# Audio tower on eight cores: keys and queries on 64x64 quadrants, split first loads, the last expert pair in token halves, and new orders

## Chip, cores and metric

The kernel runs on all 8 NeuronCores of one Trainium2 chip (two dies of four cores), each with its share of the batch; the cores do not talk to each other. The time is the device time of the slowest core in microseconds (us). Before the change the median of three runs was 193.19 us (192.66 to 193.46).

## What is computed

x is (64, 256, 64): 64 sequences of 256 steps with 64 channels. One core has 8 sequences. Three stages follow one another, each with a residual on the last two:

```python
# 1 window attention (WIN = 9), 248 tokens come out of 256
key = x_win @ W_key; qry = x_ctr @ W_qry                 # 64 x 64 each
score = tanh(qry[:, :, None] + key + b) @ v              # 9 scores a token
h = sum(x_win * softmax(score))
# 2 attention, 8 heads of 64 channels, over layernorm(h)
q, k, val = n @ WQ, n @ WK, n @ WV
h = h + softmax(q k^T / sqrt(8)) val @ Wout + bout
# 3 mixture of 8 experts (64 -> 256 -> 64), the two best of a gate, over layernorm(h)
h = h + sum_e combine[e] * (relu(n @ W1[e] + b1[e]) @ W2[e] + b2[e])
```

All is float32 but some helper matmuls.

## The kernel before

A core's 8 sequences are 4 **pairs** (p = 0 to 3) of two batches b. A pair's columns lie channels by time: the table `xt{p}` has batch 0's 64 channels on partitions 0 to 63 and batch 1's on 64 to 127. Most matmuls contract over 64 channels of one batch or one head, on half of the array's rows, and two such run together, each with a PSUM bank of its own.

Every engine has one list of steps written out by hand, at the end of its block, and does them strictly in that order: TensorE from line 1180, ScalarE from 560, VectorE from 854, GpSimd at 393, SyncE's transfers at 349. Each step `(name, p)` waits on semaphores: `filled[step]` says that TensorE has written a PSUM bank, `drained[step]` that it has been read. `PE_ORDER` (from line 42) lists TensorE's steps with the PSUM bank of each; `BANKS` says how many banks a step has. `free()` waits for the drain of whoever had those banks last.

**The start.** `load(eng, n)` (line 281) sends one group of columns of a constant table, 128 rows: group 0 (`kq_w` 256 columns, `xt0` 256, `tok` 4) on SyncE's queue, group 1 (`xt1`, `tmap`, `ident`) on ScalarE's. SyncE goes on with the attention maps (384 KB), group 2 (`xt2`, `xt3`), group 3 (constants and `x0`), Wout, group 4, and the experts' weights. TensorE's `keep_warm(n, products)` (line 875) issues filler products whose result nobody reads. `keys_queries(p)` (line 1110) does two matmuls over all 128 partitions: its weights are block diagonal, W_key twice on the diagonal and W_qry twice, and keys and queries land side by side in one bank:

```python
for k in range(2):
    last = mm(bank_of("kq", p)[:, LENGTH * k:LENGTH * k + LENGTH], kq_w[:, k, :], cst(f"xt{p}"), ...)
```

ScalarE's `keys_queries` (line 509) copies the bank. VectorE adds query and key for nine window lines (`first_sums` in three parts for pair 0, `sums(1)`), GpSimd does pairs 2 and 3 (`sums`, line 384), which wait until the scores of two pairs earlier are filled. ScalarE takes the tanh (`window_tanh`, line 517; three parts for pair 0), TensorE the scores (`window_scores`, line 1042), ScalarE copies them, TensorE turns them, VectorE subtracts the maximum (`softmax_shift`), ScalarE takes exp, VectorE normalises (`softmax_norm`, line 759), and TensorE spreads the weights into a band matrix and sums the window (`window_weights`, `window_spread`, `window_sum`). Beside it the attention's weight products are set up (`set_up_maps`, `set_up_products`).

**The middle.** Per pair: norm 1, two grams, eight row maxima (TensorE, then VectorE's `row_max`), eight scores with exp, four `attend_sum`, the inverse of the denominators (`invert` on VectorE, `inverses` on TensorE, `normalise`), `project`, norm 2, gate, eight `layer1` with relu on ScalarE, four `layer2` (one for each two experts), `expert_out` on ScalarE, `expert_rows` (turned back, two calls a pair), `weigh` on VectorE (times the gate's weights) and `expert_sum` on GpSimd. The order interleaves pairs.

**The tail.** For the last pair `experts_of` (line 218) makes three calls of `expert_rows` and `weigh`: experts 0 to 3, 4 and 5, 6 and 7, and VectorE does `expert_sum`. `weigh` (line 710) multiplies PSUM by `comb` from `gate_weights` (line 842); `expert_sum` adds the two parities, then to the residual in `res(p)`. `store(p)` (line 341) sends 124 KB of output per pair.

Of the kernel before, what the change touches and what calls it, by code (L numbers as in the profile page):

```python
# [42 lines left out]
    ("warm", 0, 0), ("kq", 0, 0), ("kq", 1, 1), ("maps", 0, 2), ("kq", 2, 0), ("sc", 0, 1), ("kq", 3, 4),  # L43
    ("scn", 0, 5), ("warm", 1, 5), ("sc", 1, 5), ("et", 0, 6), ("scn", 1, 7), ("rp", 0, 6), ("products", 0, 0),
# [48 lines left out]


TABLE, LOADS = {}, [0]
for _group in ((("kq_w", 4 * C), ("xt0", LENGTH), ("tok", 4)),
               (("xt1", LENGTH), ("tmap", 2 * C), ("ident", 128)),
               (("xt2", LENGTH), ("xt3", LENGTH)),
               (("centre", C), ("spread", 256), ("band", 128), ("lower", 64), ("rankmax", 8), ("pick", 16),
# [1214 lines left out]
```

## Time and profile before

| | |
|---|---|
| three runs | 193.46, 193.19, 192.66 us; median 193.19 |
| the profiled execution | 193.67 us |
| its span on core 1, the slowest core | 191.9 us |
| spans of the eight cores | 188.3 to 191.9 us |
| TensorE matmul busy, core 1 | 176.5 us, 92% of the span |
| VectorE / ScalarE / GpSimd busy | 116.9 (61%) / 115.7 (60%) / 37.8 us (20%) |
| chain of waits, by engine | TensorE 83%, VectorE 8%, DMA 3%, ScalarE 3% |
| read from HBM | 3.70 MB |

The profile is one execution. PE is TensorE's matmuls, PEld its weight loads, DVE VectorE, ACT ScalarE, POOL GpSimd, SP SyncE; a q behind the name is the engine's queue of instructions that are not counted as busy, DMA issues above all. L1116 is line 1116. A row of the form `out<-in 128x256` tells tiles and shapes, and `<-` in brackets tells what ended the wait before. An fp32 matmul is recorded as two instructions. The span runs from the first to the last instruction; 1.8 us of the execution's time lie around it.

### The profile page before, as it was taken

How to read it: one execution, taken by the hardware profiler on the slowest of the kernel's cores; microseconds unless marked ns; L12 is line 12 of the kernel's file. 1: busy time of each engine (PE TensorE's matmuls, PEld its weight loads, DVE VectorE, ACT ScalarE, POOL GpSimd, SP SyncE). 2: the span in 40 equal slices, each digit the busy share in tenths (PEclk: the TensorE clock that was granted, in tenths of full speed). 3: DMA queues.
4: the chain of work that ended last, by engine and by line, in shares of the span. 5: the costliest groups of instructions: out<-in, count | busy, mean ns of one | idle time of the engine just before them, and what ended most of it. 6: DMA issues, size and time to landing. Idle time of an engine off the chain costs nothing.

```text
span 191.9 us, 3733 instructions; the slowest of 8 cores (188.3 to 191.9 us)
## 1 busy us (share of the span) xinstructions
PE 176.5 (92%) x1549; PEld 87.8 (46%) x1549; DVE 116.9 (61%) x191; ACT 115.7 (60%) x167; POOL 37.8 (20%) x54
## 2 busy tenths in 40 slices
PE   3598789899999999999999999999999999999960
PEld 0485665354435445454344434534454555353420
DVE  5096757988916998581493543683148436825592
ACT  3177547865958772489784256985384297492720
POOL 3008962000010002200000020230023125603430
PEclk9999999999999999999999999999999999999995
DMA  5892000000000000000000000000000000000000
GB/s 132 232 317 93 3 0 5 0 5 2 2 2 7 2 3 0 0 5 5 0 0 0 3 3 3 3 0 0 0 3 5 26 2 3 5 22 2 3 26 26
DMA packets 2649, 4.57 MB, mean 24 GB/s; under 512 B 856, under 2 KB 1480, under 8 KB 2632
## 3 DMA queue, kind: packets, MB, share of 16 engines
q1 hardware_dynamic: 2488, 4.07, 7.0%
q10 hardware_dynamic: 144, 0.26, 0.7%
q8 instruction: 12, 0.20, 0.4%
q14 instruction: 5, 0.04, 0.1%
HBM read 3.70 MB, written 0.51 MB: 22 GB/s over the span
## 4 chain that ended last, share of the span: by engine, by line
PE 83%; DVE 8%; DMA 3%; ACT 3%; issue 1%; ACTq 0%; DVEq 0%
PE psum L949 14%; PE psum L1013 14%; PE psum L938 14%; PE psum L1001 12%; PE psum L977 4%; PE psum L1038 4%; PE psum L913 4%; DMA table<-in_table 3%; PE psum L1116 3%; PE psum L961 2%; PE psum L1137 2%; PE psum L1090 2%; PE psum L1050 2%; DVE yw L718 1%; PE psum L891 1%
## 5 line engine op out<-in xcount | busy, mean ns | idle before, releaser
L745 DVE TENSOR_REDUCE mx<-psum 128x4 f32<-128x992 f32 x32 | 36.9, 1185 | 12.5 <-PE psum L977 12.1
L403 ACT ACTIVATE hid<-psum 128x992 f32<-128x992 f32 x32 | 30.8, 1004 | 8.5 <-PE psum L938 5.5
L419 ACT ACTIVATE prob<-psum 124x992 f32<-124x992 f32 x32 | 31.0, 1004 | 5.6 <-PE psum L949 5.2
L949 PE MATMUL psum<-g,nst 64*124 64x496 f32 x128 | 31.7, 590 | 0.0
L938 PE MATMUL psum<-n2st,w1g 64*128 64x496 f32 x128 | 30.6, 593 | 0.0
L1013 PE MATMUL psum<-prob,nn 124*64 124x496 f32 x128 | 29.0, 584 | 0.0
L1001 PE MATMUL psum<-hid,w 128*64 128x496 f32 x128 | 28.4, 583 | 0.0
L370 POOL TENSOR_TENSOR stat<-stat,power 124x4 f32<-124x4 f32 x8 | 8.2, 1026 | 102.2 <-DVE stat L675 102.2
L412 ACT ACTIVATE yt<-psum,biases 128x496 f32<-128x496 f32 x16 | 10.6, 673 | 15.6 <-PE psum L1001 15.6
L427 ACT ACTIVATE ut<-psum 128x496 f32<-128x496 f32 x16 | 9.1, 581 | 12.5 <-PE psum L1013 12.4
L938 PEld LDWEIGHTS psum<-n2st,w1g 64*128 64x128 f32 x128 | 11.0, 187 | 9.2 <-issue 5.8
L1001 PEld LDWEIGHTS psum<-hid,w 128*64 128x64 f32 x128 | 8.6, 136 | 14.2 <-issue 13.3
L1013 PEld LDWEIGHTS psum<-prob,nn 124*64 124x64 f32 x128 | 8.4, 136 | 13.8 <-issue 11.4
L705 DVE TENSOR_TENSOR utn<-psum,ut 128x992 f32<-128x992 f32 x8 | 9.3, 1189 | 7.8 <-PE psum L1137 7.7
L949 PEld LDWEIGHTS psum<-g,nst 64*124 64x124 f32 x128 | 10.6, 182 | 7.0 <-issue 4.2
L376 POOL TENSOR_TENSOR yw<-yw 124x512 f32<-124x512 f32 x6 | 7.9, 1314 | 29.2 <-DVE yw L718 29.2
L718 DVE TENSOR_TENSOR yw<-psum,comb 124x1024 f32<-124x1024 f32 (+1 forms) x9 | 9.9, 1105 | 6.0 <-PE psum L913 5.9
L307 POOL TENSOR_TENSOR tanh<-kq 128x261 f32<-128x261 f32 x18 | 11.0, 653 | 13.1 <-PE psum L1050 13.1
L977 PE MATMUL psum<-nst,g 64*128 64x248 bf16 x128 | 11.9, 271 | 0.8 <-ACT g L506 0.7
L977 PEld LDWEIGHTS psum<-nst,g 64*128 64x128 bf16 x128 | 5.6, 95 | 13.7 <-issue 7.7
L526 ACT ACTIVATE tanh<-tanh,table 128x756 f32<-128x756 f32 (+1 forms) x6 | 9.2, 1554 | 1.0 <-DVE tanh L307 1.0
L1116 PE MATMUL psum<-table 128*128 128x256 f32 x16 | 5.9, 523 | 2.8 <-DMA table<-in_table 2.8
(115 smaller groups left out, 213.2 us busy)
## 6 DMA issues: line engine op xcount, KB each, us to landing
w1g<-in_experts SPq DMA_DIRECT2D x1, 516.0 KB, 9.0
hid<-in_last SPq DMA_DIRECT2D x1, 516.0 KB, 9.5
w<-in_W2T SPq DMA_DIRECT2D x1, 512.0 KB, 10.6
out<-table SPq DMA_DIRECT2D x4, 124.0 KB
table<-in_table SPq DMA_DIRECT2D x1, 396.0 KB, 8.5
prob<-in_maps SPq DMA_DIRECT2D x1, 384.0 KB, 6.5
table<-in_table SPq DMA_DIRECT2D x1, 384.0 KB, 10.3
table<-in_table SPq DMA_DIRECT2D x1, 258.0 KB, 6.1
```

The lines of the kernel that those rows point to most:

```text
L307: return engine.tensor_tensor(steps_of(to, [SKEWED + 1, n], [WIN, SPAN], [1, WIN]), steps_of(query, [1, n], [WIN, SPAN], [1, WIN]), steps_ ...
L403: nc.scalar.activation(hid[:, e, :, :], banks_of(f"l1_{e}", p)[:, :, 0:PAIR], ACT.Relu).then_inc(drained[f"l1_{e}"], 1)
L412: nc.scalar.activation(yt[:, ep, :], bank_of(f"l2_{ep}", p)[:, 0:PAIR], ACT.Identity, bias=b2[:, ep:ep + 1]).then_inc(drained[f"l2_{ep}"], 1)
L419: nc.scalar.activation(prob[0:HALF, prob_slot(p, i), :].rearrange("p (k n) -> p k n", k=2), banks_of(f"s{i}", p)[0:HALF, :, 0:PAIR], ACT.E ...
L718: V.tensor_tensor(yw[:, pp % 2, :, 0:n].rearrange("p par ep q c -> p par (ep q) c"), banks_of("yn", 2 * p + pp)[0:HALF, :, 0:4 * n * C].re ...
L745: V.tensor_reduce(to[:, :, :, b], banks_of(f"mx{i}", p)[:, :, 0:PAIR].rearrange("p r (k s) -> p r k s", k=2), AX.X, ALU.max).then_inc(drai ...
L938: last = mm(banks_of(f"l1_{e}", p)[:, c, 0:PAIR], w1[rows, e, :], tokens(n2st[rows, p % 2]), start=True, stop=True)
L949: last = mm(banks_of(f"s{i}", p)[0:HALF, par, 0:PAIR], nst[rows, p % 2, b, tt, 0:HALF], g[rows, p % 2, four, :, b * TOKENS:(b + 1) * TOKEN ...
L977: last = mm(banks_of(f"mx{i}", p)[:, par, TOKENS * k:TOKENS * k + TOKENS], hi_half(g[rows, p % 2, four, k, at:at + 128]), keys, start=True ...
L1001: last = mm(bank_of(f"l2_{ep}", p)[64 * par:64 * par + 64, 0:PAIR], w2[:, 2 * e + c, :], hid[:, e, c, :], start=(c == 0), stop=(c == 1))
L1013: last = mm(bank_of(f"av{i}", p)[64 * par:64 * par + 64, 0:PAIR], nn[0:HALF, p % 2, 2 * b + tt, 0:C], prob[0:HALF, prob_slot(p, 2 * i + tt ...
L1116: last = mm(bank_of("kq", p)[:, LENGTH * k:LENGTH * k + LENGTH], kq_w[:, k, :], cst(f"xt{p}"), start=True, stop=True)
```

## The change

1. **Keys and queries.** Four matmuls of 64 rows by 64 columns in place of two of 128 by 128. `kq_w` shrinks to [W_key, W_qry] (128 columns) and stands on both row halves. The queries read a second copy of x, `xs{p}`, with the two batches swapped, so that the four matmuls are on four different quadrants. Keys go to one bank and queries to a second (`BANKS["kq"]` is 2).
2. **Loads.** Group 0 is now `kq_w`, `tok`, `xs0` (388 columns, ScalarE's queue), group 1 `xt0` (256 columns, SyncE's). Group 2 is `xt1`, `xs1` (SyncE), group 3 `tmap`, `ident` (ScalarE), group 4 `xt2`, `xs2`, `xt3`, `xs3`.
3. **The last expert pair.** `layer2(3, 3)` computes batch 0's 248 tokens only; a new step `l2_4` computes batch 1's, `last_expert_out` drains it, and `expert_rows`, `weigh`, `expert_sum` and the store of pair 3 come in two halves.
4. **Orders.** All five lists and `PE_ORDER` are new. Named by the prediction: ScalarE copies pair 1's keys and queries ahead of the first tanh and does tanh(3) ahead of `window_out(1)`; VectorE's `set_up_maps` comes before `softmax_shift(0)`, `weigh(0, 1)` before `invert(2)`, and `gate_weights(3)` before `weigh(2, 1)`; the fillers are 4, 1, 1, 6, 1 and 1 products in place of 4 and 9.

```diff
-    "hn": 2, "kq": 1, ...
+    "hn": 2, "kq": 2, ... "l2_4": 1, ...
-for _group in ((("kq_w", 4 * C), ("xt0", LENGTH), ("tok", 4)),
-               (("xt1", LENGTH), ("tmap", 2 * C), ("ident", 128)),
-               (("xt2", LENGTH), ("xt3", LENGTH)),
+for _group in ((("kq_w", 2 * C), ("tok", 4), ("xs0", LENGTH)),
+               (("xt0", LENGTH),),
+               (("xt1", LENGTH), ("xs1", LENGTH)),
+               (("tmap", 2 * C), ("ident", 128)),
+               (("xt2", LENGTH), ("xs2", LENGTH), ("xt3", LENGTH), ("xs3", LENGTH)),
-            return ((0, 1), (2,), (3,))[pp] if p == LAST else (2 * pp, 2 * pp + 1)
+            return ((0, 1), (2,), (3,), (3,))[pp] if p == LAST else (2 * pp, 2 * pp + 1)
+        def quarters_of(p, pp):
+            return slice(2 * pp - 4, 2 * pp - 2) if pp >= 2 else slice(0, 4)
+        def tokens_of(p, ep):
+            return slice(0, TOKENS if p == LAST and ep == EP - 1 else PAIR)
 # TensorE
+            def expert_columns(bank, ep, at):
+                for c in range(2):
+                    for par in range(2):
+                        e = 2 * ep + par
+                        last = mm(bank[64 * par:64 * par + 64, at], w2[:, 2 * e + c, :], hid[:, e, c, at],
+                                  start=(c == 0), stop=(c == 1))
+                return last
+            def last_layer2():
+                free("l2_4", 0)
+                expert_columns(bank_of("l2_4", 0), EP - 1, slice(TOKENS, PAIR)).then_inc(filled["l2_4"], 1)
             def keys_queries(p):
-                for k in range(2):
-                    last = mm(bank_of("kq", p)[:, LENGTH * k:LENGTH * k + LENGTH], kq_w[:, k, :], cst(f"xt{p}"),
+                for b in range(2):
+                    rows = slice(C * b, C * b + C)
+                    mm(banks_of("kq", p)[rows, 0, 0:LENGTH], kq_w[rows, 0, :], cst(f"xt{p}")[rows, :],
+                       start=True, stop=True)
+                for b in range(2):
+                    rows, to = slice(C * b, C * b + C), slice(C - C * b, 2 * C - C * b)
+                    last = mm(banks_of("kq", p)[to, 1, 0:LENGTH], kq_w[rows, 1, :], cst(f"xs{p}")[rows, :],
                               start=True, stop=True)
 # SyncE
-            load(sp, 0)
+            load(sp, 1)
+            load(sp, 2)
             sp.dma_start(maps_in, io["maps"]).then_inc(maps_loaded, 16)
-            load(sp, 2)
-            load(sp, 3)
+            load(sp, 4)
+            load(sp, 5)
+                    sp.wait_ge(last_summed, b + 1)
+                    sp.dma_start(io["out"][p][:, 2 * b:2 * b + 2], res(p)[:, 2 * b:2 * b + 2]).then_inc(out_stored, 16)
 # ScalarE
-            load(act, 1)
+            load(act, 0)
+            load(act, 3)
-            keys_queries(0); window_tanh(0, 0); keys_queries(1); window_tanh(0, 1); window_tanh(0, 2)
+            keys_queries(0); keys_queries(1); window_tanh(0, 0); window_tanh(0, 1); window_tanh(0, 2)
```

## Rows read from the trace of the kernel before

**Rows 1.** Windows, core 1: us; each engine's busy time (instructions); granted clock, DMA share, GB/s
```profile
32.00:40.00 8.00, 7.14 (x138) 3.85 (x138) 7.97 (x10) 6.58 (x9) 0.31 (x1) 1.00 0.02 4
40.00:179.00 139.00, 139.00 (x1005) 63.73 (x1005) 80.84 (x121) 89.46 (x128) 20.45 (x21) 1.00 0.01 4
```

**Rows 2.** Spans of the cores
```profile
core 1: 191.9 us, clock 0.987
core 2: 188.3 us, clock 0.991
...
core 6: 190.9 us, clock 0.995
```

**Rows 3.** Line 1116 on cores 1, 2, 6: durations; first and last start
```profile
L1116 PE MATMUL psum<-table x16: 379/558/792, 6.9 to 15.8; 128*128 128x256 f32 x16
L1116 PE MATMUL psum<-table x16: 379/444/795, 4.5 to 12.6; 128*128 128x256 f32 x16
...
L1116 PE MATMUL psum<-table x16: 379/558/796, 6.4 to 14.9; 128*128 128x256 f32 x16
```

**Rows 4.** DMA issues: KB, us from issue to landing; 396 KB is load 3
```profile
table<-in_table SPq DMA_DIRECT2D x1, 396.0 KB, 8.5
prob<-in_maps SPq DMA_DIRECT2D x1, 384.0 KB, 6.5
...
table<-in_table SPq DMA_DIRECT2D x1, 258.0 KB, 6.1
```

**Rows 5.** Window of the first data, columns as in rows 1
```profile
2.00:3.00 1.00, 0.80 (x2) 0.29 (x3) 0.84 (x1) 0.45 (x1) 0.15 (x1) 1.00 0.66 119
```

**Rows 6.** Timeline 0 to 24 us: start, us, engine, line, tiles
```profile
6.87 3.78 PE L1116 MATMUL psum<-table 128*128 128x256 f32 x8 [2.83 <-DMA table<-in_table]
9.04 0.60 ACT L514 ACTIVATE kq<-psum 128x512 f32<-128x512 f32 x1 [5.00 <-PE psum L1116]
9.67 5.26 DVE L307 TENSOR_TENSOR tanh<-kq 128x783 f32<-128x783 f32 x4 [2.37 <-ACT kq L514]
...
10.44 2.72 PE L891 MATMUL psum<-table,prob 128*128 128x128 f32 x12
...
11.99 1.73 ACT L526 ACTIVATE tanh<-tanh,table 128x756 f32<-128x756 f32 x2
...
13.00 1.03 PE L1116 MATMUL psum<-table 128*128 128x256 f32 x4
...
13.96 1.20 PE L1050 MATMUL psum<-tanh,vplace 128*32 128x63 f32 x72
...
15.27 9.15 POOL L307 TENSOR_TENSOR tanh<-kq 128x261 f32<-128x261 f32 x15 [13.12 <-PE psum L1050]
```

**Rows 7.** Chain of waits: start, us, what; a gram on its own
```profile
59.97 0.83 PE psum L961 x4
```

**Rows 8.** Chain of waits, first normalisation and tanh(3)
```profile
18.52 0.23 DVE ssum L762
...
34.19 2.08 ACT tanh L526
```

**Rows 9.** Timeline 167 to 192 us, gate weights and tail
```profile
167.82 0.22 DVE L849 TENSOR_TENSOR comb<-rank,gmax 124x32 f32<-124x32 f32 x1
...
179.60 1.23 DVE L718 TENSOR_TENSOR yw<-psum,comb 124x1024 f32<-124x1024 f32 x1 [4.16 <-PE psum L913]
...
180.97 1.27 POOL L376 TENSOR_TENSOR yw<-yw 124x512 f32<-124x512 f32 x1 [2.51 <-DVE yw L718]
...
181.39 0.91 DVE L849 TENSOR_TENSOR comb<-rank,gmax 124x32 f32<-124x32 f32 x1
...
183.60 0.80 DVE L727 TENSOR_TENSOR yw<-yw 124x512 f32<-124x512 f32 x1
...
186.99 0.69 DVE L718 TENSOR_TENSOR yw<-psum,comb 124x512 f32<-124x512 f32 x1
...
188.17 0.43 DVE L733 TENSOR_TENSOR table<-table,yw 124x256 f32<-124x256 f32 x1
```

More of the change, by code:

```diff
@@ L587, in _ @@
+            expert_out(3, 3); last_expert_out()
         @block.vector
@@ new lines, in _ @@
+            norm1(3); row_max(2, 7); row_max(2, 5); gate_scores(0); row_max(2, 6); row_max(2, 4); row_max(3, 2)
+            row_max(3, 1); invert(1); row_max(3, 7); row_max(3, 6); normalise(1, 0); normalise(1, 1); gate_ranks(0)
+            residual(1); row_max(3, 3); row_max(3, 0); row_max(3, 5); row_max(3, 4); variance2(1); norm2(1)
+            gate_weights(0); weigh(0, 0); weigh(0, 1); invert(2); normalise(2, 0); normalise(2, 1); residual(2)
+            gate_scores(1); variance2(2); norm2(2); invert(3); gate_ranks(1); normalise(3, 0); normalise(3, 1)
@@ L1172, in expert_rows @@
                 for n, ep in enumerate(experts_of(p, pp)):
-                    for q in range(4):
+                    for q in range(4)[quarters_of(p, pp)]:
                         for par in range(2):
@@ L1195, in _ @@
-            layer1(0, 7); maxima(2, 1); maxima(2, 0); norm1_cols(3); layer1(0, 1); gate(0); layer1(0, 3); gram(3, 0)
-            layer1(0, 2); layer1(0, 6); score(2, 6); h2_rows(0); gram(3, 1); row_max(3, 3); score(2, 0)
-            layer1(0, 4); row_max(3, 0); layer2(0, 0); score(2, 2); row_max(3, 2); score(2, 4); row_max(3, 1)
-            layer1(0, 5); row_max(3, 5); score(2, 1); row_max(3, 6); score(2, 3); row_max(3, 7); score(2, 5)
-            row_max(3, 4); score(2, 7); attend_sum(2, 1); inverses(1, 1); inverses(1, 0); layer2(0, 2)
@@ new lines, in _ @@
+            score(0, 3); row_max(1, 7); score(0, 7); maxima(0, 0); window_rows(3); row_max(1, 5); score(0, 2)
+            row_max(1, 4); score(0, 6); row_max(1, 3); score(0, 1); row_max(1, 6); score(0, 5); row_max(1, 0)
+            score(0, 4); score(0, 0); row_max(1, 2); h_rows(2); maxima(1, 1); attend_sum(0, 3); attend_sum(0, 1)
+            attend_sum(0, 0); attend_sum(0, 2); row_max(1, 1); score(1, 2); norm1_cols(2); score(1, 3)
+            window_weights(3); score(1, 7); gram(2, 0); gram(2, 1); maxima(1, 0); window_spread(3); inverses(0, 1)
@@ new lines, in _ @@
+            inverses(0, 0); attend_sum(1, 1); score(1, 6); row_max(2, 0); window_sum(3); project(0); score(1, 1)
+            row_max(2, 1); score(1, 0); row_max(2, 3); score(1, 5); row_max(2, 2); score(1, 4); h2_centred(0)
+            h_rows(3); attend_sum(1, 3); attend_sum(1, 0); attend_sum(1, 2); h2_rows(0); norm2_cols(0); maxima(2, 0)
+            row_max(2, 7); norm1_cols(3); layer1(0, 7); layer1(0, 4); layer1(0, 6); gram(3, 0); row_max(2, 5)
+            layer1(0, 0); gate(0); layer1(0, 2); row_max(2, 6); layer1(0, 3); row_max(2, 4); layer1(0, 1)
@@ new lines, in _ @@
+            row_max(3, 2); layer1(0, 5); row_max(3, 1); gram(3, 1); score(2, 4); score(2, 1); row_max(3, 7)
+            row_max(3, 6); maxima(2, 1); layer2(0, 0); inverses(1, 0); inverses(1, 1); layer2(0, 3); layer2(0, 1)
+            project(1); row_max(3, 3); score(2, 0); row_max(3, 0); score(2, 5); row_max(3, 5); score(2, 3)
+            row_max(3, 4); score(2, 2); h2_centred(1); score(2, 7); score(2, 6); maxima(3, 1); maxima(3, 0)
+            layer2(0, 2); attend_sum(2, 3); attend_sum(2, 2); attend_sum(2, 0); attend_sum(2, 1); score(3, 4)
@@ new lines, in _ @@
+            norm2_cols(1); score(3, 1); score(3, 7); score(3, 5); expert_rows(0, 0); score(3, 3); layer1(1, 7)
+            score(3, 6); h2_rows(1); expert_rows(0, 1); score(3, 2); score(3, 0); layer1(1, 0); gate(1)
+            layer1(1, 1); attend_sum(3, 1); inverses(2, 1); inverses(2, 0); attend_sum(3, 0); attend_sum(3, 2)
+            project(2); attend_sum(3, 3); h2_centred(2); layer1(1, 5); layer1(1, 6); layer1(1, 3); layer1(1, 4)
+            layer1(1, 2); norm2_cols(2); layer2(1, 3); layer2(1, 2); inverses(3, 1); inverses(3, 0); layer2(1, 1)
@@ new lines, in _ @@
+            layer2(1, 0); project(3); h2_rows(2); layer1(2, 5); layer1(2, 7); h2_centred(3); layer1(2, 6)
+            layer1(2, 2); layer1(2, 1); layer1(2, 3); gate(2); norm2_cols(3); layer1(2, 4); expert_rows(1, 0)
+            layer1(2, 0); layer1(3, 3); expert_rows(1, 1); layer2(2, 3); layer2(2, 1); layer2(2, 2); layer2(2, 0)
+            layer1(3, 0); h2_rows(3); layer1(3, 1); gate(3); layer1(3, 7); layer1(3, 4); layer1(3, 2)
+            expert_rows(2, 0); layer2(3, 0); layer2(3, 1); layer1(3, 5); expert_rows(2, 1); layer1(3, 6)
@@ L1215, in constants @@
+            expert_rows(3, 0); layer2(3, 2); layer2(3, 3); expert_rows(3, 1); last_layer2(); expert_rows(3, 2)
+            expert_rows(3, 3)
 def constants():
@@ L1301, in table_of @@
             put(f"xt{p}", columns[core, p].transpose(0, 2, 1))
+            put(f"xs{p}", columns[core, p, ::-1].transpose(0, 2, 1))
             put(f"x{p}", rows[core, p].transpose(2, 0, 1, 3))
```

201 lines of the change are left out of this document (89 added, 112 removed), and 62 rows, old and new, of tables (BANKS, PE_ORDER).

## The prediction
> **What bounds the kernel now.** I read the windows of core 1 first, because the time is that of the slowest core and core 1 is it. From 40 to 179 us TensorE has no idle time at all, while VectorE is busy 58% and ScalarE 64% of it; from 32 to 40 us TensorE loses 0.86 us and VectorE is busy all the time [rows 1]. So there are three stages: a chain of waits up to some 40 us, a stage of pure matmul time in which only a stall could cost, and a tail. The spans of all cores come next, beside the start of the first keys-and-queries matmul on each of them (its line is executed by all four pairs, and "first start" is that of pair 0): core 2 starts at 4.5 and spans 188.3, core 6 at 6.4 and 190.9, core 1 at 6.9 and 191.9 [rows 2, 3]. The differences are 183.8, 184.5 and 185.0: the landing of the first load passes into the time almost one to one. That is the strongest thing the profile says, for it means that a microsecond gained at the start is not swallowed later. Last I read the timeline of the first 20 us, and of the last 12 us, where the chain has left TensorE: VectorE works without a pause from 179.6 to 188.6 [rows 8, 9].
>
> **First loads.** Before, two loads of 258 and 256 KB go out at 0.74 us and pair 0 needs the first, which lands 6.1 us later, at 6.84; from 2 to 3 us 119 GB/s move, well under half of what a busy stretch moves, so the bytes begin at some 2.3 [rows 4, 5]. After, pair 0 needs 388 columns on ScalarE's queue (388 x 4 B x 128 = 194 KB) and 256 columns on SyncE's (128 KB): 322 KB where 514 KB were in flight together. If the time after the first byte goes by bytes, (6.84 - 2.3) x 322/514 = 2.84 and the pair is there at 5.15; if it goes by the number of rows or by what other cores do, nothing is gained (both loads still have 128 rows, and core 2 had the same bytes 2.4 us earlier [rows 3]). I take 5.6, nearer to the bytes, with 5.15 and 6.84 as ends: gain 1.25 (0 to 1.7). Pair 1's load is now 256 KB behind these and ScalarE's second 128 KB: 706 KB in all. Before, 898 KB (with the maps) were there at 1.21 + 6.5 = 7.7 [rows 4], so between 514 KB at 6.84 and 898 at 7.7 it lies at 7.3. The maps (1,090 KB) come at about 8.6, the load for pairs 2 and 3, doubled to 512 KB (1,602 KB), at about 10.7, since load 3 had 1,550 KB there at 2.1 + 8.5 = 10.6 [rows 4]. The constants behind it, some 450 KB later than before, come at 12.5; their first reader, the spread behind the first normalisation, runs after 18, so they cost nothing.
>
> **Keys and queries.** One pair is four records (two fp32 matmuls, each recorded twice): 8 in 3.78 us at first, 0.47 each, and 4 in 1.03 from 13 us on, 0.26 each [rows 6]; 256 columns twice are 0.43 us at 1.2 GHz and 0.21 at 2.4. After, a pair is eight records on 64x64 quadrants. The trace has no such tile. It does have two row halves side by side: a gram's four records of 496 columns take 0.83 us, the time of two [rows 7], and the scores' 72 records of 63 columns on four column strips take 1.2 [rows 6] where one after another would take 1.9. If all four quadrants run side by side, a pair costs two records, 0.95 early and 0.5 late; if none do, eight, 3.8 and 2.1. I take the low end, since both directions of splitting are shown, and keep 3.8 as the other. Saved: 0.95 per pair early.
>
> **The path to the first scores.** TensorE: pair 0 from 5.6 to 6.55; ScalarE's copy takes 0.60 [rows 6], to 7.2. Pair 1 from 7.3 to 8.25, its copy to 8.95. The new order puts that copy ahead of the first tanh, so ScalarE stands for pair 1's load: the three tanh (0.92 each) run from 8.95 to 11.7, where before they ended at 13.7 [rows 6]. VectorE doesn't hold them up: its four sums take 5.26, by their elements 2.65 for the first three [rows 6], so from 7.25 these end at 9.9 and pair 1's at 12.5. What is queued behind the tanh on ScalarE is pair 2's copy, which is not due before 12. TensorE meanwhile runs one filler, the maps (2.7 [rows 6], from 8.7 to 11.4) and pair 2 (0.5 to 0.95), so the scores start at 12.15 instead of 13.96: 1.8 us earlier. If the clock is still low there they take up to 0.8 longer.
>
> **Behind the first scores.** VectorE's sums of pair 1 end at 12.5 and the map copies, now ahead of the shift, at 14.5, as they wait for ScalarE's copy of the query maps at 13.5; the shift ends at 15.0; the exp stands behind tanh(1) until 16.25; the normalisation starts at 16.3 instead of 18.52 [rows 8]. GpSimd's sums start with the first scores' end, at 13.4 instead of 15.27, and end 1.9 earlier [rows 6]. ScalarE's tanh(3) is moved ahead of the first norm's columns and there waits for GpSimd until 24.4; window_out(1) and norm1_cols(0) are queued behind it, to 27.7, still before their old end. So 2.2 us by the first normalisation. The old tanh(3), 2.08 us on the chain at 34.19 [rows 8], is gone from the place where TensorE lost 0.86 of 8 us [rows 1]; but VectorE was busy 7.97 of those 8, so I count 0.3 more (0 to 0.8). The rest of the quadrants' saving lies beside these waits. **Start: 2.5 us (0.3 to 3.6).**
>
> **The middle.** The same matmuls in another order. Nothing is to be won where TensorE never idles, and the order may cost. I looked at the moves that put a wait ahead of a critical tile: weigh(0,1), 1.2 us, now precedes invert(2), which TensorE needs for inverses(2); it is hidden while TensorE has scores ahead of them, and costs its 1.2 if not. I take 0 (0.3 gained to 3 lost).
>
> **The tail.** Count from the end of expert_rows(2,1) at 179.5. Before: weigh(2,1), then gate_weights(3), whose last step takes 0.91 us where it takes 0.22 elsewhere, ending with GpSimd's sum (180.97 + 1.27 = 182.24) [rows 9]; the last sum ends at 188.6, 9.1 us after the count began. After, gate_weights(3) runs earlier. TensorE: layer1 to 1.05, rows to 1.7, layer2 of the third pair to 3.4, first token half of the fourth to 4.25, rows to 4.75, second half to 5.6, last rows 5.85 and 6.35. VectorE: weigh(2,1) to 1.35, weigh(3,0) 1.75 to 3.0, its three sums to 4.7, weigh(3,1) 4.8 to 5.5, two sums to 6.4. The last pair was 0.69 + 2 x 0.43 [rows 9]. By the slope between 1,024 and 512 elements (1.23 to 0.69: 1.04 ns each) a half's weigh takes 0.43 and a sum 0.29: 2 x 0.43 + 4 x 0.29 with gaps is 2.15. End 8.55: gain 0.55. Two stores in place of one cost nothing while their issues are shorter than the two sums between them. GpSimd's three operations for pair 2 now fall on VectorE's three sums of weigh(3,0) instead of on gate_weights; the sum of 512 elements already took 0.80 beside one [rows 9], against about 0.69 by the slope. I charge 0.25: **tail 0.3 (-0.4 to 0.7).**
>
> The Trainium skill (SBUF — State Buffer, section on the two sides of SBUF) calls the port pair that VectorE and GpSimd share an exclusive lock: the later operation waits for the whole of the earlier. The 0.91 us step agrees. By it the three sums would each wait for what is left of a GpSimd operation of 0.7, up to 0.5 in all, and the tail would give 0.05.
>
> **Sum.** 193.67 (the profiled execution: span 191.9 and 1.8 around it) - 2.5 - 0.3 = 190.9. It lies 0.5 above the median of the runs, 193.19, so the same gain from there is 190.4.
>
> **Rivals.**
> (1) Slower: the quadrants do not run side by side. Every split by rows in this kernel writes two different banks; the new code lets both row halves write one bank, on different partitions. With k us for a pair early and 0.54 k late, the scores start at 5.6 + 2k + 0.5 + 2.7 + 0.54 k once k is so long that no load is waited for; against 14.0 now and with the tail's 0.3 that is a loss from k = 2.2 on. The first quadrant, then the second beside the third, then the fourth give k = 3 x 0.95 = 2.8 and a start 1.9 later than now: with the tail 194.8; all in turn, 3.8, give 197.4. For it: no row shows such a tile. Against: the partitions are disjoint, and the scores' column strips share a bank now.
> The Trainium skill (TensorEngine Tiling (Array Packing), Gotcha 1) says that different row tiles cannot access the same PSUM bank at once; that is this rival, in its milder form.
> (2) The quadrants run two at a time, k = 1.9 as now: scores at 13.6, 0.4 earlier, with 0.3 from tanh(3)'s place and 0.3 from the tail 192.2.
> (3) The first loads land no earlier, and only quadrants and orders gain: 190.4 + 1.0 = 191.5. For it: same bytes, 2.4 us apart between cores.
> (4) The middle stalls: two buffers late by one ScalarE or VectorE tile each (1.0 to 1.2 us) give 192.7, with a third 194. For it: 139 us without slack. Against: VectorE and ScalarE have 40% free there.
>
> **Chances.** Forecast 0.52 (own range 189.2 to 191.5), (1) 0.09, (2) 0.09, (3) 0.15, (4) 0.15. A measurement tells 0.5%, 1 us, from no change: faster is below 192.2. Forecast and (3) give 0.65 of it, (2) 0.05, (4) 0.03: 0.73. Same, 192.2 to 194.2: 0.15 (half of (2), most of (4)). Slower: 0.12, (1) and the end of (4). The range 188.9 to 193.6 leaves out (1) and a little on each side.
>
> **What would show it.** Eight records of keys and queries in about 1 us early; first scores near 12.2 on the slowest core; spread of starts between cores smaller; TensorE without idle time to the tail; the step of gate_weights(3) back at 0.22; the last sum 8.3 to 9 us after expert_rows(2,1). I am wrong if pair 0 starts after 6.5, if a pair takes over 2 us, or if the middle shows idle time.

## The result, and the profile after

The changed kernel takes 191.84 us (median of 12 runs, 191.33 to 192.59), the kernel before 193.06 (12 runs, 192.55 to 193.74). The ratio is 0.9941, 95% interval 0.9927 to 0.9955: faster by 1.2 us, where 2.8 was forecast. The sign and the range held; the size of the gain missed. The ratios here and below compare only executions in which neither die lagged behind the other at a lower clock (left out are three of some 220 us in e2 and e5, and five in e3 and e4).

The profiled execution took 191.53 us. Of its spans by core, the longest (cores 2 and 7) and the shortest (core 4):

```profile
core 2: 189.7 us, clock 0.994
...
core 4: 188.6 us, clock 0.992
...
core 7: 189.7 us, clock 0.992
```

They lie 1.1 us apart, where they lay 3.6 apart in the profiled execution of before. That is more than usual: over all executions with recorded spans the cores of the changed kernel lie 1.9 us apart in the mean, those of the kernel before 2.6. The mean span of a core is 189.2 against 189.8, that of the slowest core 190.2 against 191.2. From the profile of core 7, the engines' busy time and three of the DMA issues (the columns of the issues as in [rows 4]):

```profile
PE 175.5 (93%) x1574; PEld 85.8 (45%) x1574; DVE 118.8 (63%) x194; ACT 116.7 (62%) x168; POOL 38.6 (20%) x54
...
table<-in_table SPq DMA_DIRECT2D x1, 512.0 KB, 8.9
...
prob<-in_maps SPq DMA_DIRECT2D x1, 384.0 KB, 7.6
...
table<-in_table SPq DMA_DIRECT2D x1, 256.0 KB, 6.9
```

The 256 KB are pair 1's columns with their swapped copy. The maps, issued at 1.66 us, now take 7.6 us to land, where they took 6.5 [rows 4]. The timeline of core 7 shows what that does; it answers to [rows 6]:

```profile
4.54 0.69 PE L1151 MATMUL psum<-table 64*64 64x256 f32 x2 [0.51 <-DMA table<-in_table]
4.56 0.69 PE L1155 MATMUL psum<-table 64*64 64x256 f32 x2
5.02 0.64 PE L1151 MATMUL psum<-table 64*64 64x256 f32 x2
5.04 0.64 PE L1155 MATMUL psum<-table 64*64 64x256 f32 x2
8.20 0.69 PE L1151 MATMUL psum<-table 64*64 64x256 f32 x2 [2.53 <-DMA table<-in_table]
...
9.27 0.60 PE L906 MATMUL psum<-rden 128*128 128x496 bf16 x1
9.65 2.77 PE L916 MATMUL psum<-table,prob 128*128 128x128 f32 x12
...
9.89 2.55 ACT L546 ACTIVATE tanh<-tanh,table 128x756 f32<-128x756 f32 x3
...
12.36 0.58 PE L1151 MATMUL psum<-table 64*64 64x256 f32 x2
...
13.09 1.20 PE L1084 MATMUL psum<-tanh,vplace 128*32 128x63 f32 x72
...
16.84 0.22 DVE L786 TENSOR_REDUCE ssum<-sexp 63x8 f32<-63x72 f32 x1 [1.12 <-ACT sexp L474]
```

Pair 0's eight quadrant records run from 4.54 to 5.68, all four quadrants side by side. Then TensorE waits 2.53 us for pair 1's load. Everything behind it on TensorE (one filler, the maps, pair 2) is pushed back, and the first scores start at 13.09. The chain of waits names the same load, from 1.21 us for 6.95 us:

```profile
1.21 6.95 DMA table<-in_table
```

On core 2, which spans as long, pair 1 is there at 6.26, and it is the maps' own load that TensorE waits for:

```profile
9.07 2.93 PE L916 MATMUL psum<-table,prob 128*128 128x128 f32 x12 [1.15 <-DMA prob<-in_maps]
```

On both cores the maps take 2.8 to 2.9 us. On all eight it is 2.43 to 2.93 (mean 2.81), where before five of them took 1.50 to 1.75 (mean 1.90). By these durations TensorE is at 1.2 GHz there, though the profile's granted clock stands at 1.00 in this stretch already.

The same two stretches as in [rows 1], on core 7:

```profile
32.00:40.00 8.00, 7.25 (x67) 2.92 (x63) 7.93 (x9) 4.20 (x8) 0.00 (x0) 1.00 0.01 4
40.00:179.00 139.00, 138.92 (x1021) 64.40 (x1021) 82.55 (x124) 91.27 (x129) 20.88 (x21) 1.00 0.01 4
```

VectorE's and GpSimd's timeline of the tail on core 7, which answers to [rows 9]:

```profile
174.65 1.38 DVE L855 TENSOR_TENSOR duel<-beats,table 124x256 f32<-124x256 f32 x1
176.06 1.03 DVE L859 TENSOR_TENSOR beats<-duel 124x256 f32<-124x256 f32 x1
...
178.47 0.21 DVE L873 TENSOR_TENSOR comb<-rank,gmax 124x32 f32<-124x32 f32 x1
178.58 2.35 DVE L741 TENSOR_TENSOR yw<-psum,comb 124x1024 f32<-124x1024 f32 x2
...
179.94 1.27 POOL L388 TENSOR_TENSOR yw<-yw 124x512 f32<-124x512 f32 x1 [2.25 <-DVE yw L741]
180.96 0.80 DVE L751 TENSOR_TENSOR yw<-yw 124x512 f32<-124x512 f32 x1
...
181.29 1.06 POOL L389 TENSOR_TENSOR yw<-yw 124x256 f32<-124x256 f32 x1
181.79 0.84 DVE L753 TENSOR_TENSOR yw<-yw 124x256 f32<-124x256 f32 x1
...
182.42 0.79 POOL L393 TENSOR_TENSOR table<-table,yw 124x256 f32<-124x256 f32 x1
...
182.66 0.83 DVE L757 TENSOR_TENSOR table<-h,yw 124x256 f32<-124x256 f32 x1
183.53 0.69 DVE L741 TENSOR_TENSOR yw<-psum,comb 124x512 f32<-124x512 f32 x1
...
186.68 0.29 DVE L757 TENSOR_TENSOR table<-table,yw 124x128 f32<-124x128 f32 x1
```

The last sum ends at 186.97, and 2.7 us are left to the end of the span. Before, it ended at 188.60 with 3.3 left. These distances are alike on all eight cores: 2.60 to 2.80 and 3.17 to 3.32.

Two cuts of the span, taken on all eight cores of each profiled execution, carry the rest of the argument: the start of the query and key maps on TensorE, and the start of the first window weights (the first read of the normalised scores). Worked out from the timelines, lowest, mean and highest of the cores, in us:

```
kernel                       pair 0's k&q   maps start          window weights(0)    behind it (span - weights)
before                       4.5 5.6  6.9    7.7  9.13 10.4     17.4  18.88  20.9    170.93
changed                      4.0 4.3  4.5    8.6  9.09  9.7     17.8  18.34  19.0    170.84
start alone                  4.0 4.2  4.5    8.3  8.83  9.3     18.4  19.49  20.4    170.84
split alone                  4.4 5.4  6.7    7.9  8.96 10.3     17.3  18.74  20.5    170.57
orders alone, filled         4.7 5.7  6.4    8.4  9.58 10.3     17.7  18.67  19.3    171.22
full width, filled           3.8 4.0  4.2    7.1  7.70  8.1     16.4  16.88  17.2    170.82
... with the heavy loads     4.0 4.5  5.0    8.4  8.96  9.3     17.0  17.95  18.8    170.94
changed, ranks first         4.0 4.2  4.5    8.4  8.94  9.4     17.6  18.12  18.5    170.48
changed, small GpSimd sum    4.0 4.2  4.6    8.5  8.98  9.6     17.5  18.56  19.1    169.98
changed, filled              4.1 4.3  4.7    8.3  8.81  9.3     17.6  18.55  19.5    170.72
full, filled, ranks first    3.9 4.1  4.4    7.6  8.03  8.9     16.8  17.12  17.5    170.48
two quadrants, light loads   4.0 4.0  4.2    7.3  7.71  8.3     16.8  16.97  17.3    170.77
```

What the change does is in its second row. Pair 0 is there 1.35 us earlier in the mean, and the maps start where they did. The slowest core's maps come 0.8 earlier because the cores are closer together. The first scores start even later than before in the mean of the cores (12.55 against 11.84), as the maps ahead of them are slow, and only the new orders behind them bring the window weights 0.54 forward (with the old orders, in the start alone, these come 0.61 later than before).

A third cut shows what the orders do to the middle. From the window weights to the end of expert_rows(2,1) it takes 158.6 us before and in the split alone, and 159.1 in the changed kernel and in every run with the new orders whose clock stays up (159.0 to 159.2, e5 to e12). The orders cost some 0.55 us there. TensorE's idle time in the stretch hardly changes (2.2 us on core 1 before, 2.4 on core 7 after); two of the new filler products, recorded at some 0.4 us each, lie in it. That these are the cost is not tested.

### The profile page after: what moved, and what is told of

Its sections match the earlier page's. It is cut to its first block, busy times and chain, and to the rows that moved or that the text cites. A ratio compares the mean times of both kernels' runs of the same rounds, so it can differ in the third digit from the quotient of the medians.

```text
span 189.7 us, 3796 instructions; the slowest of 8 cores (188.6 to 189.7 us)
## 1 busy us (share of the span) xinstructions
PE 175.5 (93%) x1574; PEld 85.8 (45%) x1574; DVE 118.8 (63%) x194; ACT 116.7 (62%) x168; POOL 38.6 (20%) x54
## 4 chain that ended last, share of the span: by engine, by line
PE 75%; DVE 13%; ACT 5%; DMA 4%; issue 2%; SPq 0%; ACTq 0%; DVEq 0%
PE psum L1047 14%; PE psum L974 14%; PE psum L963 14%; PE psum L1023 11%; DMA table<-in_table 4%; PE psum L1072 4%; PE psum L1002 3%; PE psum L938 3%; DVE yw L741 2%; PE psum L986 2%; ACT tanh L546 2%; PE psum L1124 2%; PE psum L1176 2%; DVE mx L769 2%; DVE sn L795 1%
## 5 line engine op out<-in xcount | busy, mean ns | idle before, releaser
L1023 PE MATMUL psum<-hid,w 128*64 128x496 f32 (+1 forms) x136 | 28.5, 560 | 0.0
L1047 PE MATMUL psum<-prob,nn 124*64 124x496 f32 x128 | 28.0, 581 | 0.0
L741 DVE TENSOR_TENSOR yw<-psum,comb 124x1024 f32<-124x1024 f32 (+2 forms) x10 | 9.9, 1007 | 17.0 <-PE psum L938 17.0
L425 ACT ACTIVATE yt<-psum,biases 128x496 f32<-128x496 f32 (+1 forms) x16 | 10.4, 661 | 14.8 <-PE psum L1023 14.7
L974 PEld LDWEIGHTS psum<-g,nst 64*124 64x124 f32 x128 | 10.1, 182 | 6.5 <-issue 3.2
L526 ACT ACTIVATE g<-psum 128x992 f32<-128x992 f32 x8 | 8.0, 1003 | 3.5 <-PE psum L986 3.5
```

Source lines behind the costliest of these rows:

```text
L425: nc.scalar.activation(yt[:, ep, at], bank_of(f"l2_{ep}", p)[:, at], ACT.Identity, bias=b2[:, ep:ep + 1]).then_inc(drained[f"l2_{ep}"], 1)
L741: V.tensor_tensor(yw[:, min(pp, 2), :, 0:n, qs].rearrange("p par ep q c -> p par (ep q) c"), banks_of("yn", 2 * p + pp)[0:HALF, :, seen_co ...
L974: last = mm(banks_of(f"s{i}", p)[0:HALF, par, 0:PAIR], nst[rows, p % 2, b, tt, 0:HALF], g[rows, p % 2, four, :, b * TOKENS:(b + 1) * TOKEN ...
L1023: last = mm(bank[64 * par:64 * par + 64, at], w2[:, 2 * e + c, :], hid[:, e, c, at], start=(c == 0), stop=(c == 1))
L1047: last = mm(bank_of(f"av{i}", p)[64 * par:64 * par + 64, 0:PAIR], nn[0:HALF, p % 2, 2 * b + tt, 0:C], prob[0:HALF, prob_slot(p, 2 * i + tt ...
```

## The experiments

The runs e1 to e4, e5 to e8 and e9 to e12 were each timed on one chip, another for each four, with the kernel before beside them: 192.89, 193.09 and 193.03 us. Ratios are to it.

### Each part of the change alone (e1 to e3)

**e1, the start alone:** quadrants, swapped copies and the new loads, with the orders and the tail of before.

```diff
-            keys_queries(0): two 128x128 matmuls from xt0
+            keys_queries(0): four 64x64 matmuls from xt0 and xs0
-            load(sp, 0); maps; load(sp, 2); load(sp, 3)   # ScalarE: load 1
+            load(sp, 1); load(sp, 2); maps; load(sp, 4); load(sp, 5)   # ScalarE: loads 0 and 3
```

> The kernel before with only the quadrants, the swapped copies and the new groups of loads; its own orders, one keys-and-queries bank more. Theory (the start's gain is real but smaller than forecast, because pair 1's load and the maps take over as the gate): pair 0 starts at 4.0 to 4.6 us on every core, pair 1 at 7 to 8.2, the first scores some 0.9 us earlier than before on the slowest core, and the time is 0.5 to 0.9 us under the kernel before (192.2 to 192.6). Rival (the start gives all of the 1.2 us measured and the orders and the tail nothing): 191.8. Second rival (the new loads are worth nothing without ScalarE's new order): 193.0.

192.94 us, ratio 0.9993 (0.9976 to 1.0010): nothing, where 0.5 to 0.9 us was expected. The second rival has the time right. On core 0:

```profile
12.24 0.64 PE L1125 MATMUL psum<-table 64*64 64x256 f32 x2
12.80 2.12 PE L1054 MATMUL psum<-tanh,vplace 128*32 128x63 f32 x72
```

The first scores take 2.12 us where the same 72 records take 1.20 in [rows 6]: the records ahead of them are as long as at the low level of TensorE's clock as well, 0.64 us for two; pair 3's, behind them, come down to 0.38. The granted clock is recorded as 1.00 all the while, so this is read from durations alone. My reading, not tested, is that TensorE had little to do between its loads and reaches the scores while still slow. Six of the eight cores have scores of 1.26 to 2.12 us. From the maps to the window weights it takes 10.66 us in the mean, 9.76 before.

**e2, the split alone:** the last expert pair in token halves with two stores, everything else as before.

```diff
-            layer2(3, 3); expert_rows(3, 2)
+            layer2(3, 3); expert_rows(3, 1); last_layer2(); expert_rows(3, 2); expert_rows(3, 3)
-            store(3)
+            store(3, 0); store(3, 1)
```

> The kernel before with only the last expert pair in two token halves and two half stores. Theory (VectorE bounds the tail, so the split adds its 0.5 us there, and what it gives back is the shorter last store): VectorE's last sum 0.5 us later than before, the time from it to the end 0.5 us shorter, together 0 (192.9 to 193.2). Rival (the split gives what the prediction had for it, the last rows come earlier): 192.4 to 192.7.

192.82 us, ratio 0.9993 (0.9972 to 1.0014). On every core the last sum ends 9.31 us after expert_rows(2,1), where it was 9.12, and 2.69 are left behind it, where it was 3.25. So the split costs 0.19 us and the smaller last store gives back 0.56; in the time the 0.36 can't be told from nothing.

**e3, the orders alone:** all new orders, with before's loads, keys and queries and tail.

> The kernel after with the keys and queries, the loads and the last expert pair of the kernel before: only the orders are new. Theory (the orders neither win nor lose in the middle, and in the tail GpSimd's sums now fall on VectorE's three sums of weigh(3,0)): within 0.3 us of the kernel before (192.8 to 193.4). Rival (the orders bring most of the gain by tanh(3)'s place): 192.2 or less. Second rival (they cost, and the start hides it): 193.8.

197.86 us, ratio 1.0216 (1.0158 to 1.0273): slower by 5 us, far outside what the theory and both rivals had. On four cores the granted clock fell: to half until some 36 us on cores 1, 2 and 7, for a shorter time on core 6. Core 1, TensorE's timeline and then the windows (columns as in [rows 1]: length, busy of TensorE, weight loads, VectorE, ScalarE, GpSimd, clock, DMA share, GB/s):

```profile
15.61 1.20 PE L1067 MATMUL psum<-tanh,vplace 128*32 128x63 f32 x72
18.14 0.42 PE L1083 MATMUL psum<-table,sn 63*96 63x63 f32 x4 [1.33 <-DVE sn L784]
```

```profile
16.00:20.00 4.00, 2.40 (x77) 1.88 (x66) 2.87 (x7) 1.39 (x5) 4.00 (x8) 0.99 0.02 6
20.00:28.00 8.00, 8.00 (x114) 6.93 (x112) 3.38 (x9) 3.48 (x7) 5.09 (x8) 0.50 0.01 2
28.00:36.00 8.00, 7.55 (x106) 4.77 (x106) 3.73 (x11) 4.45 (x6) 1.01 (x1) 0.50 0.01 3
```

From some 20 to 36 us the clock stands at 1.2 GHz, and the core spans 195.4. What TensorE did before the fall is in the first two rows: 1.33 us idle behind the second scores, with a few short products around. The four cores whose clock fell had 1.24 to 1.40 us of it; the other four had 0.64 or 0.65, kept the full clock, and span 188.6 to 190.5. All seven executions have such cores, other ones each time: the slowest core's mean clock is 0.945 to 0.966.

### What the start is worth without the quadrants (e4 to e6)

**e4, full width:** the changed kernel, with keys and queries as two full-array matmuls on block-diagonal weights again and no swapped copies. The loads stay split.

```diff
-for _group in ((("kq_w", 2 * C), ("tok", 4), ("xs0", LENGTH)), (("xt0", LENGTH),),
-               (("xt1", LENGTH), ("xs1", LENGTH)), ...
+for _group in ((("kq_w", 4 * C), ("tok", 4)), (("xt0", LENGTH),),
+               (("xt1", LENGTH),), ...
```

> The kernel after with keys and queries over the full array from x alone, no swapped copy: 0.5 MB less to load, pair 0 waits for 261 KB and pair 1 for 128 KB more, but each pair takes 1.9 us early in place of 0.95. Theory (pair 1's load and the maps are the gate of the start, so fewer bytes ahead of them are worth more than the quadrants' 0.9 us): pair 1's matmuls start by 6.5 us, the maps' by 8.5, and the time is 0 to 0.7 us under the kernel after (191.1 to 191.8). Rival (matmul time counts at the start as the prediction had it): 0.9 to 1.8 us over it (192.7 to 193.6).

195.88 us, ratio 1.0136 (1.0093 to 1.0179), against an expected 191.1 to 191.8, but with two kinds of cores:

```profile
core 0: 193.7 us, clock 0.954
...
core 4: 191.5 us, clock 0.967
...
core 7: 187.6 us, clock 0.989
```

Six cores span 187.5 to 188.2, less than any core of the changed kernel's profiled execution; cores 0 and 4 lost the clock, as in e3, and so did others in each of the five further executions. Core 0:

```profile
17.02 0.42 PE L1100 MATMUL psum<-table,sn 63*96 63x63 f32 x4 [1.33 <-DVE sn L795]
```

The gap is the same 1.33 us. It doesn't decide alone: four cores had 1.42 or 1.43 us of it and kept the clock. So the fall is a risk of the gap, not its certain result.

**e5, full width, filled:** e4 with five filler products in that gap.

```diff
-("sc", 1, 6), ("et", 0, 7)
+("sc", 1, 6), ("warm", 6, 4), ("et", 0, 7)
-window_scores(1); window_weights(0)
+window_scores(1); keep_warm(6, 5); window_weights(0)
```

> The changed kernel with keys and queries as full-array products with block-diagonal weights again (no quadrants, no batch-swapped copies), as in the run e4, and five more filler products on TensorE behind the second window scores, where e4 had 1.33 us of idle time before the granted clock went to 0.50. Theory (the quadrants are not what pays, the lighter start is; the clock is what it costs): TensorE stays at full clock on every core, all spans are like e4's undisturbed ones, 187.5 to 188.3 us, and the time is about 189.8, 1.7% under the kernel before. Rival (the quadrants pay by themselves, or the clock falls for another reason than this gap): the clock still falls to 0.50 on some cores from about 18 us on, and the time stays at 194 to 196.

190.10 us, ratio 0.9833 (0.9808 to 0.9857). The spans of the profiled execution are 187.3 to 187.9, and no single core loses the clock in any execution. Core 2:

```profile
4.21 3.32 PE L1150 MATMUL psum<-table 128*128 128x256 f32 x8 [0.17 <-DMA table<-in_table]
...
7.96 1.60 PE L916 MATMUL psum<-table,prob 128*128 128x128 f32 x12 [0.22 <-DMA prob<-in_maps]
...
15.66 1.22 PE L906 MATMUL psum<-rden 128*128 128x496 bf16 x5
17.17 0.42 PE L1100 MATMUL psum<-table,sn 63*96 63x63 f32 x4 [0.29 <-DVE sn L795]
```

Pairs 0 and 1 run as one piece of 3.32 us without waiting for a load between them; the filler leaves 0.29 us of the gap. The wider products cost nothing, as they fill the time in which the loads come, and by its durations TensorE is already at the high clock for the maps (1.60 us instead of 2.77). The chain of waits on this core goes from pair 0's load through VectorE's sums for both pairs to the second tanh, and no later load is on it.

**e6, the orders alone, filled:** e3 with the same five products.

> The run e3 (the new orders on the start and the tail of before) with five filler products behind the second window scores. Theory (the orders cost time only where TensorE stands idle for over a microsecond there and its clock then falls): the clock stays up on all cores and the time is 192 to 193.5, the kernel before's within 0.3%. Rival (the orders themselves are slower): 195 or more with the granted clock at 1.0 throughout.

192.82 us, ratio 0.9989 (0.9971 to 1.0006), spans 189.0 to 190.4. The filler takes the whole 5 us back. So e3's loss was the clock, and the orders by themselves neither gain nor lose a measurable time. None of the three parts does alone (0.9993, 0.9993, 0.9989): the 1.2 us come only with the new start and the new orders together. No run has just these two; the split adds 0.36 at most (e2).

### Bytes or quadrants (e10 to e12)

**e10, heavy loads:** e5 with as many columns in the loads ahead of the maps as the changed kernel has; those of the swapped copies are loaded and not read.

```diff
-(("kq_w", 4 * C), ("tok", 4)), ... (("xt1", LENGTH),), ...
+(("kq_w", 4 * C), ("tok", 4), ("xs0", 128)), ... (("xt1", LENGTH), ("xs1", LENGTH)), ...
```

> The run e5 with as many bytes in the loads as the changed kernel has: the columns that the batch-swapped copies of pairs 0, 1 and 2 take are loaded and not used. Theory (what makes the changed kernel slower than e5 is the bytes of the swapped copies, which put off pair 1's load and the maps behind it): pair 1's keys and queries wait until 6.3 to 8.2 us as in the changed kernel, the maps start near 9.5 to 10, and the time is 191.5 to 192.3. Rival (the quadrant products themselves are what costs, or the five filler products are the gain): 190.1, as e5.

192.12 us, ratio 0.9958 (0.9939 to 0.9977), against e5's 0.9833: the bytes cost 2.0 us between the medians (2.4 by the ratios). The mean core is some 1.4 us longer, and the rest is that the cores lie further apart. Core 6, one of the two slowest:

```profile
4.36 2.08 PE L1150 MATMUL psum<-table 128*128 128x256 f32 x4 [0.32 <-DMA table<-in_table]
7.07 2.07 PE L1150 MATMUL psum<-table 128*128 128x256 f32 x4 [0.63 <-DMA table<-in_table]
...
9.35 2.47 PE L916 MATMUL psum<-table,prob 128*128 128x128 f32 x12
```

On this and two other cores pair 1 waits again; on the other five pair 0 itself starts later and both pairs run as one piece. The maps start at 8.96 in the mean instead of 7.70, as in the changed kernel (9.09). Other profiled executions with light loads have 7.71 and 8.03 (e12, e9), with heavy ones 8.81 to 8.98 (e7, e8, e11), so the difference is clear of their scatter. The span of starts grows with it: 17.0 to 18.8 at the window weights, 16.4 to 17.2 in e5.

e10 also answers another rival, that the changed kernel is slow because its quadrants leave TensorE at the low clock for the maps (mean 2.81 us, 1.90 in e10). With the same bytes the full array takes 192.12 us and the quadrants 191.84 (with the filler too, in e11, 191.91). So at equal bytes the quadrants, with all that they bring, are worth nothing that can be measured; whether their saving and the low clock cancel there is not shown.

**e11, the changed kernel with the filler:**

> The changed kernel with the five filler products behind the second window scores and nothing else. Control for e5: the changed kernel's clock never fell, so if e5's lead over it is the loads' and not the filler's, this one is no faster: 191.8 to 192.3, the five products of 1.2 us standing in a wait of 0.8 us. Rival (the filler is the gain): about 190.1.

191.91 us, ratio 0.9950 (0.9930 to 0.9970), as the changed kernel without it. The filler is no gain where the clock doesn't fall.

**e12, two quadrants:** e5 with keys and queries on the two diagonal quadrants, from x alone and with weights of 128 columns.

```diff
+                for k in range(2):
+                    for b in range(2):
+                        last = mm(banks_of("kq", p)[rows, k, 0:LENGTH], kq_w[rows, k, :], cst(f"xt{p}")[rows, :], ...)
```

> The run e5 with keys and queries on the two diagonal 64x64 quadrants only, from x alone: no batch-swapped copies, weights of 128 columns where e5 has 256, four products a pair, two side by side. Theory (quadrants are worth nothing once they need no copy, since two at a time take what the full array takes; 64 KB less ahead of pair 0 is all that is left): pair 0 and pair 1 take 1.9 to 2.3 us each at the low clock, the time is 189.8 to 190.3. Rival (64x64 products in the same bank stand in each other's way when they come from the diagonal): 3 us or more a pair and 191.5.

189.77 us, ratio 0.9834 (0.9813 to 0.9855), the same as e5. Core 7:

```profile
3.97 2.66 PE L1152 MATMUL psum<-table 64*64 64x256 f32 x16
6.56 0.38 PE L906 MATMUL psum<-rden 128*128 128x496 bf16 x1
8.27 1.60 PE L916 MATMUL psum<-table,prob 128*128 128x128 f32 x12 [1.33 <-DMA prob<-in_maps]
```

Here it is the maps' load that TensorE waits for, on five of the eight cores. While the loads are light the time is the same, however the products are cut.

### The tail (e7, e8) and the two together (e9)

**e7, ranks first:** in the changed kernel VectorE does `gate_ranks(3)` ahead of `weigh(2, 0)`.

```diff
-gate_scores(3); weigh(2, 0); gate_ranks(3); gate_weights(3); weigh(2, 1)
+gate_scores(3); gate_ranks(3); weigh(2, 0); gate_weights(3); weigh(2, 1)
```

> The changed kernel with one thing moved: VectorE's gate_ranks(3) goes ahead of weigh(2,0), into the 2.4 us in which VectorE waited at 170.6 us, where GpSimd's last sums do not run beside it yet. Theory (in the tail VectorE is late by the gate's chain, which stood beside GpSimd's sums and took 1.38 and 1.03 us where it takes 0.42 and 0.62 alone): weigh(2,1) starts when its rows are ready, the last sum ends 0.5 to 0.8 us earlier, time 191.2. Rival (the tail is set by ScalarE and TensorE: expert_out, last layer, rows): last sum at the same distance from the rows, time unchanged.

191.56 us, ratio 0.9906 (0.9873 to 0.9938), which overlaps the changed kernel's interval; the stretch behind the window weights is 0.36 us shorter (170.48 against 170.84). On every core the last sum ends 8.68 us after expert_rows(2,1) instead of 9.03. The size is below the forecast 0.5 to 0.8, and the time alone doesn't show it.

**e8, a small last sum on GpSimd:** pair 2's second expert sum is cut to one column of its last addition, so those experts are missing from pair 2's output.

> The changed kernel with GpSimd's expert sum of pair 2, second half, left out but for one column of the last addition (so pair 2's output lacks those experts). It measures what the sums on GpSimd cost VectorE beside them. Theory (the two engines hold each other up at their shared access to SBUF): VectorE's three additions of expert_sum(3,0) take 0.42 to 0.60 us each instead of 0.80, and the last sum ends 0.7 to 1.0 us earlier, time about 191.0. Rival (these additions are as long without GpSimd, or others wait on rows in any case): durations 0.80 as before, or the last sum no earlier, time 191.8.

191.32 us, ratio 0.9899 (0.9873 to 0.9924); behind the window weights 0.86 us shorter. VectorE on core 5:

```profile
181.23 0.69 DVE L753 TENSOR_TENSOR yw<-yw 124x512 f32<-124x512 f32 x1
181.96 0.43 DVE L755 TENSOR_TENSOR yw<-yw 124x256 f32<-124x256 f32 x1
182.42 0.43 DVE L759 TENSOR_TENSOR table<-h,yw 124x256 f32<-124x256 f32 x1
```

The three additions take 0.69, 0.43 and 0.43 with GpSimd silent, 0.80, 0.84 and 0.83 beside it. That is a cost of 0.92 us, and nearly all of it is on the path to the last store: the last sum ends 8.15 us after expert_rows(2,1) instead of 9.03, on all cores.

**e9, e5 with e7's move:**

> The run e5 (full-array keys and queries, small loads, five filler products behind the second window scores) with VectorE's gate_ranks(3) ahead of weigh(2,0) as in e7. Theory (start and tail add up, since TensorE is busy without a gap between them): 190.1 less the 0.3 that e7 gained, 189.8. Rival (the gain of e7 lay in the noise between jobs): 190.1, as e5.

189.67 us, ratio 0.9831 (0.9809 to 0.9853). Behind the window weights it is 0.34 us shorter than e5 (170.48 against 170.82), but the time can't be told from e5's. This kernel, e5 and e12 all beat both kernels of the case, by 3.0 to 3.4 us against the one before and some 2 against the changed one.

## Why the prediction missed its size

Two steps failed, both in the term "Start: 2.5 us". The landing times of the later loads (pair 1 at 7.3, the maps at 8.6) were too early for the slowest cores, and a gain read on one late core was taken for the gain of the median run. By the prediction's own steps:

1. **First loads, pair 0: right in kind, too cautious.** Forecast 5.6, measured 3.97 to 4.54 on the eight cores, better even than the end 5.15. That came with 322 KB in flight where there were 514; what makes it better than the bytes is not shown. In e12, with 194 KB, pair 0 starts at 3.97 on core 7, which is about where TensorE's own first filler ends.
2. **First loads, pair 1 and the maps: the first step that failed.** Forecast 7.3 and 8.6. Pair 1 came at 7.24 in the mean but at 8.20 on core 7, and the maps' load landed at 8.6 to 9.3. TensorE began the maps at 9.65 on core 7; the mean over the cores is 9.09, where before it was 9.13. The prediction did the sum of bytes (706 and 1,090 KB) but drew the landing times from the line between two rows of before, 384 KB in 0.86 us. That is 457 GB/s, where the busiest slice of the kernel before moves 317 and the changed kernel 210 to 238 on its cores from 3 to 9 us. It never asked what the same split would give without the copies. e10 against e5 answers that: 192 KB more ahead of the maps cost 2.0 us of time.
3. **"The landing of the first load passes into the time almost one to one" [rows 2, 3]: not so.** The slowest core gained 2.3 us at pair 0 (6.87 to 4.54), and the time 1.2. My reading is that in the kernel before a late first load went with late later loads, and the change moved only the first of them.
4. **Keys and queries: right.** Eight records in 1.1 us early against 0.95 forecast, 0.66 late against 0.5. The evidence was stronger than the prediction had it: by its own rule (a record is its columns twice) the scores' 72 records would take 3.8 us one after another, not 1.9. But e10, e12 and e5 show that the saving was worth nothing. The Trainium skill (TensorEngine Tiling (Array Packing), Gotcha 1) says that different row tiles cannot use one PSUM bank at the same time. In this kernel both row halves wrote one bank, on disjoint partitions, side by side, in these 1.1 us; the measurement decides, and rival (1) is out.
5. **The path to the first scores.** Forecast 12.15, measured 13.09 on core 7 (1.20 us long, so the clock had risen). What was late is TensorE's own queue: maps to 12.4, then pair 2. ScalarE's tanh, on which the forecast hung, ended at 12.44 and was not the gate. The first normalisation begins at 16.84, forecast 16.3, before 18.52. By the first window weights the latest core gained 2.0 us, the mean of the cores 0.5.
6. **Start, as a term: 2.5 forecast; its scale is the second step that failed.** Between the two profiled executions the slowest core gained 2.08 at the window weights and the execution 2.14 in all (193.67 to 191.53). The medians gained only 1.22, as the profiled execution of before lay 0.61 above its median over 12 and that of the changed kernel 0.31 below. So of the 1.6 us that are missing 0.9 come from these two executions. The prediction saw the 0.5 but carried the same gain over to the median. The gain lies about half in the mean span (189.8 before, 189.2 after) and half in drawing the cores together, so an execution with a late core gains more than a usual one.
7. **Middle 0: within its range, with a loss of 0.55.** TensorE is busy 138.92 of 139 us. The move of tanh(3), for which 0.3 was counted, gave 0.11 of TensorE's time from 32 to 40 us (7.25 against 7.14), as VectorE is still busy 7.93 of 8, and the stretch as a whole lost 0.55 (the third cut above).
8. **Tail 0.3: within its range, its items not.** From the end of expert_rows(2,1) the last sum ends after 9.03 us, forecast 8.8, before 9.1; with what lies behind the last sum the tail gained 0.64. `gate_weights(3)` went back to 0.21 for its last step, as forecast, and the orders alone (e6) give 8.84. But `gate_weights(3)` starts where `gate_ranks(3)` lets it, and that one now stands beside GpSimd: 1.38 and 1.03 us for two steps. The three sums of `weigh(3,0)` came to 2.53 with gaps, where 1.95 was counted. The Trainium skill (SBUF — State Buffer, the two sides of SBUF) describes the lock that the prediction charged at 0.25 and gave up to 0.5. The trace agrees with the rule, as the sums that start at 181.79 and 182.66 each end 0.28 us behind the GpSimd operation beside them, and e8 puts the cost at 0.92. Not forecast was a gain of 0.6 between the last sum and the end of the span (3.3 to 2.7), with a last store of 62 KB instead of 124; e2 shows it alone.
9. **The rivals.** (1), (2) and (3) are out by the first rows of core 7. Of (4), 2.3 us in the middle, there is the loss of 0.55 and no more. What happened was on no list: the first load early, the second and third not. That (3) names 191.5 (its own sum gives 191.4) is a coincidence of size.

Left open: which of the two things in e1, the low clock at the first scores or the old place of the fillers and copies, costs the rest of its 0.9 us. And no run tells why the clock fell on two cores of e4 and stayed on four with the same gap.

## What to carry to other kernels

When a load is cut to let the first work start sooner, write down when every later load of the start lands, and whether the engine's second and third tile were the gate all along. A copy of an input that saves products costs its bytes exactly where the queue is fullest. Compare a change of the start by a cut behind it on all cores (here the first window weights), not by the slowest core of one execution: that one gained 2.1 us here where the median gained 1.2. And before a start is tightened, look for idle gaps of TensorE in its lightly loaded stretch: one of 1.3 us cost some 5 us of clock on some cores here, and five filler products took it away.

## What the runs showed of the hardware

- A fall of the granted clock to 0.50 for some 4 to 16 us on single cores, with TensorE busy 8.00 of 8 us under it (e3, core 1), after 1.24 to 1.40 us without a matmul in a start that is busy otherwise (e3, e4). In e4 it costs cores 0 and 4 about 6 and 4 us beside the six others, and five filler products in the gap end it (e5, e6). Four cores of e4 had 1.42 or 1.43 us and kept the clock.
- At the start TensorE's records are as long as at 1.2 GHz while the granted clock is recorded as 1.00 (the maps: up to 2.93 us in the changed kernel, 1.60 in e5).
- Four 64x64 quadrants run fully side by side: eight fp32 records of 256 columns in 1.1 us, also with both row halves in one bank on disjoint partitions.
- Ahead of the maps, 192 KB more on queues that are already moving 218 to 247 GB/s (3 to 9 us, e5 and e10) put the maps' start off by 1.26 us in the mean of the cores, and the time by 2.0.
- VectorE's additions of 256 elements take 0.42 us alone and up to 0.84 beside GpSimd; one step of the gate took 1.38.
- From the last sum to the end of the span it takes 2.7 us with a last store of 62 KB and 3.3 with one of 124 KB.
